# The last eighth of the score adds: from VectorE to GpSimd

### What is the reference?

```python
q = (x @ Wq_pk).reshape(b, n, P, HEADS, DIM_KEY).transpose(2, 0, 1, 3, 4)
sim = jnp.einsum('pbnhd,pkhd->pbnhk', q, pk_keys)
scores, idx = jax.lax.top_k(sim, PK_TOPK)
...
score = (scores[0][..., :, None] + scores[1][..., None, :]).reshape(b, n, HEADS, PK_TOPK * PK_TOPK)
final_scores, pk_idx = jax.lax.top_k(score, FINAL_TOPK)
...
final_scores = jax.nn.softmax(final_scores, axis=-1)
...
k = jnp.einsum('bnhk,bnhkd->bnhd', kv_scores, keys_table[ind])
v = jnp.einsum('bnhk,bnhkd->bnhd', kv_scores, values_table[ind])
```

### What does the change do?

Each chunk's add is done by GpSimd. VectorE's `add`, its semaphore `dv_ready` and the test `on_vector` go, and every wait that asked one of two semaphores asks `dp_ready`. Turning the next head's first scores into PSUM banks 2 and 3 no longer waits for VectorE's adds of the head before.

```diff
-VEC_EVERY, VEC_AT = 8, 1
-VCH = 2 * CH // VEC_EVERY
-PCH = 2 * CH - VCH
...
         def nth(h, c):
-            before = len([x for x in range(c + 1) if on_vector(x)])
-            return h * VCH + before if on_vector(c) else h * PCH + c + 1 - before
+            return h * 2 * CH + c + 1
...
             def spread(h, c):
-                sp.wait_ge(s.dv_ready if on_vector(c) else s.dp_ready, nth(h, c))
+                sp.wait_ge(s.dp_ready, nth(h, c))
...
             for h in range(H):
                 for c in range(2 * CH):
-                    if not on_vector(c):
-                        add(h, c)
+                    add(h, c)
...
             def exps(h, c):
-                act.wait_ge(s.dv_ready if on_vector(c) else s.dp_ready, (NS // VEC_EVERY if on_vector(c) else NS - NS // VEC_EVERY) + nth(h, c))
+                act.wait_ge(s.dp_ready, NS + nth(h, c))
...
-            def add(h, c):
-                dve.wait_ge(s.w_ready, 2 * (h * 2 * CH + c) + 2)
-                dve.wait_ge(s.s0_out, 2 * h + 2)
-                dve.wait_ge(sp_in[c % NS], 16 * (h * (2 * CH // NS) + c // NS + 1))
-                for a, (lo, hi) in enumerate(SPLIT):
-                    last = nc.vector.tensor_tensor(d_sb[:, c % ND, lo:hi], sp_sb[:, c % NS, lo:hi], ps[:, 2 + a, 0:hi - lo], ALU.add)
-                last.then_inc(s.dv_ready, 1)
...
-            add(0, VEC_AT)
             for h in range(H):
                 for c in range(2 * CH):
-                    if on_vector(c + 2) and c + 2 < 2 * CH:
-                        add(h, c + 2)
-                    elif c + 2 == 2 * CH + VEC_AT and h < H - 1:
-                        add(h + 1, VEC_AT)
                     weigh(h, c)
...
                 if half == 0:
                     pe.wait_ge(s.next_done, NEXT_STEPS * h + 13)
-                    if h:
-                        pe.wait_ge(s.dv_ready, NS // VEC_EVERY + h * VCH)
```

More of the change, by code:

```diff
@@ L109 @@
 s1_stored settled even_ready
-sp0 sp1 sp2 sp3 sp4 sp5 sp6 sp7 dp_ready dv_ready e_ready w_ready w_used acc0_done acc_read
+sp0 sp1 sp2 sp3 sp4 sp5 sp6 sp7 dp_ready e_ready w_ready w_used acc0_done acc_read
 tab0 tab1 tab2 tab3 tab4 tab5 tab6 tab7
@@ L254, in settle @@
             eng.sem_inc(s.settled, 1)
-        def on_vector(c):
-            return c % VEC_EVERY == VEC_AT
         def nth(h, c):
-            before = len([x for x in range(c + 1) if on_vector(x)])
-            return h * VCH + before if on_vector(c) else h * PCH + c + 1 - before
+            return h * 2 * CH + c + 1
         moew = part(s0t[:], [128, 5, E_ * D])
@@ L501, in _ @@
             nc.gpsimd.memset(s1f[:, :, FLAT:WIDE], 0.0).then_inc(s.even_ready, 1)
-            pool.sem_inc(s.dp_ready, NS - NS // VEC_EVERY)
-            pool.sem_inc(s.dv_ready, NS // VEC_EVERY)
+            pool.sem_inc(s.dp_ready, NS)
             nc.gpsimd.memset(rq0[:], 0.0)
@@ L611, in first_out @@
                 if half == 0 and h > 1:
-                    act.wait_ge(s.dp_ready, NS - NS // VEC_EVERY + (h - 1) * PCH)
+                    act.wait_ge(s.dp_ready, NS + (h - 1) * 2 * CH)
                 lo, hi = SPLIT[half]
```

### Where does the old version spend its time?

How to read it: one execution, slowest core, us unless ns; L and a number is a source line. 1 busy time by engine, 2 the same in 40 slices (tenths; PEclk the granted TensorE clock), 3 DMA queues, 4 the chain that set the end, 5 groups by cost and what they waited for, 6 DMA issues and landing times.

```text
span 631.2 us, 8413 instructions
## 1 busy us (share of the span) xinstructions
PE 558.8 (89%) x2099; PEld 320.0 (51%) x2099; DVE 475.4 (75%) x1578; ACT 380.7 (60%) x860; POOL 405.2 (64%) x338
## 2 busy tenths in 40 slices
PE   3346949999999999999999999999999999879595
PEld 1022736555646655565555565555656655634232
DVE  2454668998998999989899998989878777462511
ACT  2231246686768677776867787776878777520231
POOL 2761047798788788878878887878888797200000
PEclk9998558999999999999999999999999999859678
DMA  6000177799788888878788887888798770200000
GB/s 213 1 0 1 32 275 258 241 309 304 235 285 245 275 263 260 274 244 272 258 268 261 272 276 244 259 268 282 231 286 270 236 246 31 85 0 0 1 0 13
DMA packets 48176, 122.61 MB, mean 194 GB/s; under 512 B 5504, under 2 KB 6176, under 8 KB 48000
## 3 DMA queue, kind: packets, MB, share of 16 engines
q1 hardware_dynamic: 48128, 122.08, 60.7%
HBM read 120.28 MB, written 1.77 MB: 193 GB/s over the span
## 4 chain that ended last, share of the span: by engine, by line
PE 55%; DVE 25%; ACT 10%; issue 6%; POOL 4%; DMA 0%; DVEq 0%; ACTq 0%; POOLq 0%
PE ps L1255 32%; DVE rings L956 11%; ACT ps L688 4%; PE ps L1371 2%; DVE rings L949 2%; DVE zbc L331 2%; PE ps L1164 2%; DVE zbc L853 2%; PE ps L1269 1%; PE ps L1420 1%; PE ps L1403 1%; ACT a L665 1%; PE ps L1216 1%; PE ps L1284 1%; DVE a L979 1%
## 5 line engine op out<-in xcount | busy, mean ns | idle before, releaser
L512 POOL TENSOR_TENSOR rings<-sp_sb,s0t 128x770 f32<-128x770 f32 x224 | 371.8, 1683 | 112.0 <-DVE rings L956 73.5
L1255 PE MATMUL ps<-rings,tab_sb 128*128 128x384 f32 (+1 forms) x1024 | 366.0, 499 | 8.5 <-DVE rings L956 4.2
L688 ACT ACTIVATE ps<-rings,eps_sb 128x384 f32<-128x384 f32 (+1 forms) x512 | 278.5, 576 | 109.8 <-DVE rings L956 99.5
L956 DVE SCALAR_TENSOR_TENSOR rings<-rings,ps 128x384 f32<-128x384 f32 (+1 forms) x512 | 260.3, 550 | 45.2 <-ACT ps L688 38.8
L1255 PEld LDWEIGHTS ps<-rings,tab_sb 128*128 128x128 f32 x1024 | 183.5, 190 | 141.7 <-DVE rings L956 37.8
L949 DVE TENSOR_TENSOR rings<-sp_sb,ps 128x384 f32<-128x384 f32 x64 | 32.2, 544 | 2.8 <-ACT s0t L614 2.8
L331 DVE RECIPROCAL zbc<-zbc 64x386 f32<-64x386 f32 (+4 forms) x9 | 20.6, 2286 | 15.6 <-ACT zbc L319 15.5
L316 ACT ACTIVATE zbc<-zbc 64x386 f32<-64x386 f32 (+4 forms) x9 | 4.4, 489 | 32.0 <-DVE zbc L325 32.0
L1164 PE MATMUL ps<-m_sb,x 64*128 64x256 f32 x48 | 19.0, 548 | 4.1 <-DVE x L332 4.1
L1371 PE MATMUL ps<-s0t 128*128 128x386 f32 x44 | 17.1, 540 | 3.2 <-ACT s0t L716 3.2
L729 ACT ACTIVATE sp_sb<-ps,bn 128x772 f32<-128x772 f32 x8 | 8.0, 994 | 19.7 <-PE ps L1403 12.3
(11 more groups left out here) (268 smaller groups left out, 601.0 us busy)
## 6 DMA issues: line engine op xcount, KB each, us to landing
sp_sb<-s1d SPq DMA_DIRECT2D x256, 385.0 KB, 4.3
tab_sb<-in_table SPq DMA_DIRECT2D x64, 256.0 KB, 4.6
s1d<-s0t SPq DMA_DIRECT2D x4, 385.0 KB, 5.0
s0t<-in_moe_w SPq DMA_DIRECT2D x1, 1280.0 KB, 5.4
zbc<-in_pkw SPq DMA_DIRECT2D x1, 256.0 KB, 3.5
wqo_sb<-in_wqo SPq DMA_DIRECT2D x1, 256.0 KB, 3.7
const_sb<-in_const SPq DMA_DIRECT2D x1, 224.5 KB, 3.3
out<-rest SPq DMA_DIRECT2D x2, 96.5 KB, 2.2
```

The source lines that it names most:

```text
L512: tt(d_sb[:, c % ND], sp_sb[:, c % NS], s0r[:, h % 2], ALU.add).then_inc(s.dp_ready, 1)
L688: nc.scalar.activation(ps[:, a, 0:hi - lo], d_sb[:, c % ND, lo:hi], ACT.Exp, bias=eps_sb[:, 2:3]).then_inc(s.e_ready, 1)
L956: nc.vector.scalar_tensor_tensor(w_sb[:, c % NW, lo:hi], d_sb[:, c % ND, lo:hi], 0.0, ps[:, a, 0:hi - lo], ALU.is_ge, ALU.mult).then_inc(s ...
L1255: last = mm(ps[:, 4 + a, 0:hi - lo], tab_sb[:, c // GRP, c % GRP], w_sb[:, c % NW, lo:hi], start=(c == 0), stop=(c == 2 * CH - 1))
```

### What were the times without the change?

| | before |
|---|---|
| median of 3 runs | 631.55 us |
| the profiled execution: its own time / its span | 633.29 us / 631.2 us |
| busy: TensorE matmul (PE) | 558.8 us (89%) |
| busy: VectorE (DVE) | 475.4 us (75%) |
| busy: GpSimd (POOL) | 405.2 us (64%) |
| busy: ScalarE (ACT) | 380.7 us (60%) |
| DMA queue of the kernel, share of 16 engines | 60.7% |
| chain that ended last, by engine | PE 55%, DVE 25%, ACT 10%, issue 6%, POOL 4% |
| of it: adds on VectorE (`DVE rings L949`) | 2% |
| of it: `weigh` (`DVE rings L956`) / exponential (`ACT ps L688`) / gather (`PE ps L1255`) | 11% / 4% / 32% |

### What happened to the run time?

Run time went down by 1.6%.

The kernel takes 622.17 us after the change (median of 4 runs, 620.61 to 623.02) against 632.02 us before beside it (4 runs): the ratio is 0.984, with a 95% interval of 0.9814 to 0.9866. It is 9.85 us faster.

What follows compares the result with a forecast made beforehand. The prediction took the steps as a ring of four engines with little slack, TensorE close behind VectorE and GpSimd becoming as tight. From 631.6 us it took 4 for VectorE's relief and added 8 for GpSimd: about 635 us, between 625 and 646.

Steps and rivals of the forecast that it cites:

- The relief of VectorE: Loop over heads: 64 VectorE instructions, about 4 us a head, go; the whole gain is taken as 4 us.
- a late head: Head of 55.4 us after two of 56.1; VectorE's other work is 2.8 us in 30 less, the head 0.7 shorter.
- upper bound for the relief: Chain of waits: VectorE's adds hold 2% of the span, so removing them returns at most 12.6 us.
- GpSimd's 32 new adds: GpSimd: 54 us more work, 6.6 us a head; loss taken as 1 us a head, 8 us in all.
- GpSimd becomes as tight as TensorE: GpSimd after the change: 32 adds are 53.9 us a head, 96% of the present pace.
- ScalarE will wait for it, and that costs: Quick stretches: no VectorE add makes up time, so ScalarE waits for GpSimd; 1 us a head, 8 in all.
- The floor itself: GpSimd's own least time after the change: 1.68 us a step, 53.9 us for 32 adds.
- both terms: Whole kernel: a gain of 4 us from VectorE's relief and a loss of 8 us from GpSimd's added work.
- TensorE lies close behind: Loop over heads: TensorE is busy for nearly all of a stretch, so relieving VectorE returns less than its time.
- the lead absorbs all bursts: Adds' four-step lead keeps GpSimd off the path; about 1 us in most heads returns, 624 us; faster by over 0.2%: 0.36.

### Why was the prediction wrong?

The direction was wrong: 635 us was forecast (625 to 646), slower, and 622.17 us was measured, 9.85 us faster than before.

The main cause of the gain is VectorE's time. Each of its 32 adds was a pair of instructions that held VectorE for about 1.0 us between two weighings, and TensorE, which multiplies the weighed chunk, ran dry behind it: its weight loads waited 37.8 us for the weighing before and 13.3 us after. With equal, useless adds put back on VectorE, and all real ones left on GpSimd, the kernel took 631.66 us, the time of before, and that wait was back at 38.4 us; with only the waits of these adds put back it took 622.32 us, the time of after.

The relief of VectorE was put at 4 us. It measured 9.3 to 9.5 us. This step failed: the price of VectorE's time was read off a late head, in which VectorE's other work thins out by 2.8 us in 30 and which was only 0.7 us shorter, and this was put down to TensorE, close behind. TensorE's own length of a head shows in the traces after: 54.38 us for a middle head, the same in the kernel after and in the run in which these adds were done by nobody. The late head took 55.40 us before and takes 54.32 us now, so before the change it still lay 1.08 us above what it can be. It was not TensorE that kept it there, but VectorE's adds, which it still had: with the useless adds put back it takes 55.40 us again. A middle head took 56.13 us before, and taking the adds away gave back all of the 1.75 us that it lay above TensorE's length.

The forecast also had an upper bound for the relief, the 2% of the span (12.6 us) that the chain before puts on VectorE's adds, and cut it down to 4 us. The loop over the heads lost 11.7 us, close to that bound, but such a share is no price: where VectorE's time was put back in small pieces the page gives these 2% of the chain as well, and they cost 6.2 us.

GpSimd's 32 new adds were put at 8 us of loss. They measured nothing that the runs could tell from zero: with 31 of them done by no engine at all the kernel took 622.89 us, no less than with GpSimd doing them. The step that failed is the one from "GpSimd becomes as tight as TensorE" to "ScalarE will wait for it, and that costs". The floor itself was right: 32 adds of 1.685 us are 53.9 us of a head of 54.38. But GpSimd had idled for VectorE (73.5 us before, 13.1 after), so the work went into that idle time, and with the adds up to four steps ahead GpSimd, 1% below the pace of the limit, set nothing here. ScalarE did wait longer for GpSimd, 15.3 us in place of 10.1, and TensorE's waiting fell all the same. With both terms as measured the forecast's sum would have been 631.6 - 9.4 + 0, about 622 us.

That TensorE lies close behind was right: the chain after runs through it alone over whole heads, and 84% of the span. The forecast also named the way in which it could be wrong: the lead absorbs all bursts, and VectorE's time on the chain comes back for about 1 us a head, 624 us. That is what happened; the measured size is 1.75 us in a middle head.

The Trainium skill, "Perfetto Trace Analysis", section "Optimizing Scalar/DVE Operations", warns that moving operations between VectorE and GpSimd might not help, as they share an SBUF port. The traces here don't show that loss: the adds on GpSimd, the moved ones among them, took 1685 ns in the mean (1683 before), VectorE's weighing stayed at 550 ns, and the kernel gained 9.85 us.

### What carries over to other kernels?

Idle time of an engine that only waits for the late engine is room that can be filled: work moved there relieved the late engine and, in this case, cost nothing. The gain ends where another engine's own work becomes the limit. That limit shows as a repeated length, here a head of 54.38 us, the same whether GpSimd did 256 or 224 adds; a run that leaves the moved work out altogether finds it before the work is moved. How far a stretch lies above that length bounds what a relief can give (1.75 us of 56.13 here); how another stretch answered to less work of another kind doesn't tell it, nor does a share of the chain. A stand-in for an operation must take its operands from the same memories, or it measures another thing.

### What did the runs show of the hardware?

In the run with useless adds at the old places whose operands both lay in SBUF, an add on VectorE was in the mean 2.0 to 2.3 times as long (1076 and 1284 ns a half) as one with an operand in PSUM (540 and 549 ns), and 64 of these instructions took the kernel from 622.17 to 672.05 us. The operands alone don't make it slow: 13 of the 32 pairs took 1.01 or 1.02 us, as with an operand in PSUM, and the other 19 took 1.95 to 3.75 us. One of the quick pairs, and GpSimd's add at the same time:

```profile
344.75 2.81 POOL L505 TENSOR_TENSOR rings<-sp_sb,s0t 128x770 f32<-128x770 f32 x1 [0.72 <-DVE rings L949]
344.87 1.01 DVE L942 TENSOR_TENSOR scratch<-s0t 128x384 f32<-128x384 f32 x2
```

Here GpSimd's add is the long one, 2.81 us in place of the 1.69 us of the kernel after. The Trainium skill, "SBUF — State Buffer", section "SBUF: two separate sides", states that a VectorE operation with two SBUF inputs and a GpSimd operation that reads SBUF take a shared pair of ports as an exclusive lock, and the later one is blocked for the whole of the earlier one. The trace agrees that one waits for the other: a pair of halves took 3.74 us beside an unbroken run of GpSimd adds, and where the pair took 1.01 us GpSimd's add took 1.1 us more than in the kernel after. That it is always the later one is not shown: in the lines above GpSimd's record starts 0.12 us ahead of VectorE's. VectorE's old adds read one operand from PSUM, and so fall outside this rule; they took 544 ns a half in the loop with GpSimd's adds.

In the profiled executions the span shrank by 10.0 us though the loop, from GpSimd's first add to the end of the last head, lost 11.7. The stretch ahead of the first add was 1.6 us shorter, and the end of the kernel, whose instructions the change leaves alone, took 95.9 us after and 92.5 before. The granted clock of TensorE differs there, 0.50 of full speed (its level of 1.2 GHz, full speed being 2.4 GHz) against 0.64 to 0.67 on average in the same stretch before. Two windows of it (columns: length, then PE, PEld, DVE, ACT and POOL busy, clock, DMA share, GB/s), before:

```profile
585.00:595.00 10.00, 3.50 (x6) 1.30 (x7) 6.07 (x8) 1.10 (x2) 0.00 (x0) 0.64 0.00 0
595.00:605.00 10.00, 9.60 (x30) 5.54 (x29) 1.49 (x9) 4.26 (x8) 0.00 (x0) 0.67 0.01 2
```

and after:

```profile
572.00:582.00 10.00, 3.77 (x5) 1.07 (x6) 5.42 (x7) 1.11 (x2) 0.00 (x0) 0.50 0.00 0
582.00:592.00 10.00, 9.76 (x22) 4.83 (x20) 1.92 (x9) 4.16 (x8) 0.00 (x0) 0.50 0.01 2
```

TensorE's work ahead of the fall was much the same in both: in the two windows of 10 us in front of these it was busy for 10.00 and 7.50 us before, at a clock of 0.88 and 1.00, and for 10.00 and 7.23 us after, at 0.89 and 0.96. With the waits of VectorE's adds put back alone the end took 620.3 - 526.98 = 93.3 us, and with 31 adds done by nobody, where the loop is as short as after the change, 618.9 - 526.33 = 92.6 us, as before. The four runs of the kernel after took 620.61 us at a mean granted clock of 0.932, and 622.01 to 623.02 us at 0.926 or 0.927. So I take the 3.4 us for a scatter of the clock and not for a cost of the change.
